# Dense experts: weight splits placed in the attention before, and a reordered opening and close

**Trace summary.** How to read it: one execution, slowest core, us unless ns; L and a number is a source line. 1 busy time by engine, 2 the same in 40 slices (tenths; PEclk the granted TensorE clock), 3 DMA queues, 4 the chain that set the end, 5 groups by cost and what they waited for, 6 DMA issues and landing times.

```text
span 627.1 us, 9063 instructions; the slowest of 8 cores (619.0 to 627.1 us)
## 1 busy us (share of the span) xinstructions
PE 519.0 (83%) x3283; PEld 403.1 (64%) x3283; DVE 440.4 (70%) x809; ACT 334.6 (53%) x697; POOL 120.7 (19%) x151
## 2 busy tenths in 40 slices
PE   2745489178998999998877787997999999989996
PEld 2313278134757999856556543997468857679995
DVE  2378966665757998766699975576486356689985
ACT  0666763522376786457655621653254435677771
POOL 0000000021410000046367723000363215000000
PEclk9956599687999999996567789999899999999999
DMA  8999999899500444400000000397000000014100
GB/s 253 325 348 344 337 348 342 305 332 324 183 2 2 176 177 170 178 5 1 1 0 1 1 0 1 137 314 254 1 2 3 1 2 1 1 27 178 61 1 15
DMA packets 9421, 80.80 MB, mean 129 GB/s; under 512 B 1281, under 2 KB 1826, under 8 KB 2466
## 3 DMA queue, kind: packets, MB, share of 16 engines
q1 hardware_dynamic: 9378, 80.23, 37.5%
HBM read 80.00 MB, written 0.23 MB: 128 GB/s over the span
## 4 chain that ended last, share of the span: by engine, by line
PE 55%; DVE 26%; DMA 5%; ACT 5%; issue 5%; DVEq 1%; POOL 1%; ACTq 0%; SPq 0%; PEldq 0%; POOLq 0%; PEld 0%
PE bank L1649 9%; PE bank L1615 9%; PE bank L310 5%; DMA slot<-in_wte 4%; DVE arena L2568 4%; PE bank L1295 3%; DVE wte_parts L490 3%; PE bank L733 3%; DVE arena L2556 2%; PE bank L1892 2%; PE bank L1888 1%; PE bank L1903 1%; PE bank L1283 1%; PE bank L699 1%; DVEq L2605 1%
## 5 line engine op out<-in xcount | busy, mean ns | idle before, releaser
L310 PE MATMUL bank<-resident 128*128 128x512 bf16 (+1 forms) x318 | 83.8, 397 | 24.3 <-POOL rounded L2195 9.3
L1649 PE MATMUL bank<-split_mem 128*128 128x304 f32 x480 | 74.3, 304 | 7.1 <-DVE split_mem L1770 3.9
L1615 PE MATMUL bank<-split_mem 128*128 128x304 f32 x480 | 75.6, 306 | 1.0 <-ACT wide L1692 1.0
L1649 PEld LDWEIGHTS bank<-split_mem 128*128 128x128 f32 x480 | 69.1, 190 | 8.2 <-issue 4.3
L1615 PEld LDWEIGHTS bank<-split_mem 128*128 128x128 f32 x480 | 69.9, 191 | 1.8 <-ACT wide L1692 1.5
L310 PEld LDWEIGHTS bank<-resident 128*128 128x128 bf16 x318 | 30.1, 102 | 61.5 <-issue 19.9
L462 ACT ACTIVATE slot<-slot 128x896 f32<-128x896 f32 x45 | 42.1, 938 | 13.4 <-DMA slot<-in_wte 13.4
L490 DVE TENSOR_REDUCE wte_parts<-slot 128x3 f32<-128x2688 f32 x12 | 35.3, 2951 | 15.4 <-DMA slot<-in_wte 15.4
L1770 DVE TENSOR_TENSOR split_mem<-wide,split_mem 128x608 fp32r<-128x608 f32 x48 | 37.9, 790 | 9.9 <-ACT split_mem L1681 9.3
L2209 POOL TENSOR_TENSOR arena<-arena 128x608 f32<-128x608 f32 x24 | 35.7, 1487 | 24.7 <-DVE arena L2556 15.5
L2568 DVE TENSOR_TENSOR_SCAN arena<-arena,bank 128x304 f32<-128x304 f32 x48 | 35.0, 771 | 4.0 <-ACT arena L2446 2.1
(11 more groups left out here) (390 smaller groups left out, 1169.0 us busy)
## 6 DMA issues: line engine op xcount, KB each, us to landing
slot<-in_wte SPq DMA_DIRECT2D x27, 1344.0 KB, 16.6
slot<-in_experts SPq DMA_DIRECT2D x24, 1344.0 KB, 7.6
late<-in_late SPq DMA_DIRECT2D x1, 3360.0 KB, 28.0
late<-in_wo SPq DMA_DIRECT2D x1, 1728.0 KB, 17.0
slot<-in_wte SPq DMA_DIRECT2D x3, 448.0 KB, 10.1
rest<-in_rest SPq DMA_DIRECT2D x1, 1281.0 KB, 12.9
arena<-in_patches SPq DMA_DIRECT2D x1, 912.0 KB
arena<-in_w_emb SPq DMA_DIRECT2D x1, 576.0 KB
```

The lines of the kernel that those rows point to most:

```text
L310: nc.tensor.matmul(bank[:, b, first:], constants[:, 0:P], constants[:, first:], start=True, stop=True)
L1615: last = nc.tensor.matmul(bank[:, n % 4, 0:TOKENS], r32(w), r32(x), start=(i == 0), stop=(i == len(pairs) - 1))
L1649: last = nc.tensor.matmul(bank[:, y, 0:TOKENS], r32(w2[:, f, own:own + P]), r32(x), start=(e == 0 and f == 0 and i in (0, 3)), stop=(e == ...
```

**Starting point.**

- device time, median of 3 runs: 626.66 us (625.9 to 628.41)
- the profiled execution: 628.88 us, span of its slowest core 627.1 us
- spans of the eight cores: 619.0 to 627.1 us, mean granted TensorE clock 0.892 to 0.911
- TensorE busy: 519.0 us (83%)
- VectorE busy: 440.4 us (70%)
- ScalarE busy: 334.6 us (53%)
- GpSimd busy: 120.7 us (19%)
- second-half products, L1649: x480, 9% of the chain that ended last
- first-half products, L1615: x480, 9% of the chain
- high part of first weights, L1558, ScalarE: x16, mean 1479 ns
- low part of first weights, L1573, VectorE: x16, mean 1752 ns
- dense layers in the trace: products from 188.1 to 263.9 us and from 545.0 to 620.0 us

**Task.**

```python
h2 = layernorm(x)                       # T x 192, T = 304 on one core
logits = h2 @ gate_w.T + gate_b         # T x 8
top_val, top_idx = top_k(logits, 2)
score = softmax(top_val)
cw = zeros(T, 8).at[arange(T)[:, None], top_idx].add(score)
for e in range(8):
    he = gelu(h2 @ w1[e].T + b1[e], approximate=False)   # T x 768
    ye = he @ w2[e].T + b2[e]                            # T x 192
    out = out + cw[:, e:e + 1] * ye
```

**Modification.** The splits of both weights of expert 0 and of the first weights of expert 1 are issued within and right after the attention (ScalarE after the first copy of the tokens, VectorE ahead of the layernorm), for which the split memory is laid out so that these weights lie above what the attention uses. The four halves of x (high and low part of its first 128 and of its last 64 features) are signalled singly. The warm-up products behind the logits go. Expert 0's first four hidden tiles open with the products that need only the high part of the first 128 features; the logits are turned after two of them. Gates are turned and spread one tile earlier, and the second spread stands behind the first ten products of expert 0's second half. The kept copy of the gates, which only the biases read, moves behind the first two gatings. Expert 0's split is written out, with expert 2's first low part after its second low part; expert 7's second weights are split one piece earlier; the biases' products move ahead of expert 7's second half.

```diff
@@ -152,7 +152,7 @@
 JOIN_FROM = 4
-TURN_GATES_AT, SPREAD_GATES_AT = FT + 2, FT + 3
+TURN_GATES_AT, SPREAD_GATES_AT = FT + 1, FT + 2
 SSM_FIRST = 2
@@ -162,6 +162,7 @@
 OUTPUT_BANK = (7, 0, 1)
+OPENED = 4
 SPARSE_PAIRS = ((0, 1), (2,))
@@ -210,8 +211,8 @@
             pass
+        moe_mem = sb("moe_mem", [P, ARENA + ROUNDED - SPLIT_COLS])
         split_mem = sb("split_mem", [P, SPLIT_COLS])
-        moe_mem = sb("moe_mem", [P, ARENA + ROUNDED - SPLIT_COLS])
         staged = sb("staged", [P, TILES * DIM])
@@ -836,7 +837,7 @@
-            def act(self, act):
+            def act(self, act, following):
                 copies, v_sum, v_in = cnt("tokens_copied", self.g0), cnt("v_sum", self.u0[1]), cnt("v_in", self.u0[1])
@@ -879,6 +880,7 @@
                 copy(0)
+                following.ahead_act(act)
                 value(0, 0)
@@ -1466,7 +1468,6 @@
                                  start=False, stop=True).then_inc(cnt("logit_sum").sem, 1)
-                warm(4, 1)
@@ -1524,13 +1525,11 @@
                 s = Carve(split_mem)
-                self.w1_high, self.w1_low = ([s(P, 2, HIDDEN) for _ in range(2)] for _ in range(2))
-
-                self.w2 = [s(P, FT, 2 * DIM) for _ in range(2)]
                 self.hid_high, self.hid_low = ([s(P, FT, TOKENS) for _ in range(2)] for _ in range(2))
                 self.xa_high, self.xa_low, self.xb = (s(P, TOKENS) for _ in range(3))
-
                 self.select, self.gates_T, self.gates_high = s(P, EXPERTS), s(P, TOKENS), s(P, TILES, EXPERTS)
+                self.w2 = [s(P, FT, 2 * DIM) for _ in range(2)][::-1]
+                self.w1_high, self.w1_low = ([s(P, 2, HIDDEN) for _ in range(2)] for _ in range(2))
                 self.gate_parts, self.fold = c(P, TILES, 3 * EXPERTS), c(P, KB)
@@ -1588,6 +1587,13 @@
                 self.w1_act(act, 0)
+                self.w2_act(act, 0)
+                self.w1_act(act, 1)
+
+            def ahead_dve(self, dve):
+                self.w1_dve(dve, 0)
+                self.w2_dve(dve, 0)
+                self.w1_dve(dve, 1)
@@ -1601,26 +1607,41 @@
+                def part(e, f, products):
+                    n, own = FT * e + f, slice(f * P, (f + 1) * P)
+                    high, low = self.w1_high[e % 2], self.w1_low[e % 2]
+                    pairs = [(high[:, 0, own], self.xa_high), (low[:, 0, own], self.xa_high), (high[:, 0, own], self.xa_low),
+                             (high[:, 1, own], self.xb), (low[:, 1, own], self.xb)]
+                    for i in products:
+                        w, x = pairs[i]
+                        last = nc.tensor.matmul(bank[:, n % 4, 0:TOKENS], r32(w), r32(x), start=(i == 0), stop=(i == len(pairs) - 1))
+                    return last
+
+                def opening():
+                    halves = cnt("x_halves", 4 * q)
+                    pe.wait_ge(w1_low.sem, w1_low.done(0))
+                    pe.wait_ge(halves.sem, halves.done(0))
+                    for f in range(OPENED):
+                        pe.wait_ge(h_ready.sem, h_ready.done(f - 4))
+                        part(0, f, (0, 1))
+                        if f == 1:
+                            self.turn_logits(pe)
+                    pe.wait_ge(halves.sem, halves.done(3))
+                    for f in range(OPENED):
+                        part(0, f, (2, 3, 4)).then_inc(h_sum.sem, 1)
+
                 def first(e, tiles=range(FT)):
...
                         return
-                    high, low = self.w1_high[e % 2], self.w1_low[e % 2]
                     pe.wait_ge(w1_low.sem, w1_low.done(e))
                     for f in tiles:
-                        n, own = FT * e + f, slice(f * P, (f + 1) * P)
-                        pairs = [(high[:, 0, own], self.xa_high), (high[:, 0, own], self.xa_low), (low[:, 0, own], self.xa_high),
-                                 (high[:, 1, own], self.xb), (low[:, 1, own], self.xb)]
+                        n = FT * e + f
                         pe.wait_ge(h_ready.sem, h_ready.done(n - 4))
-                        for i, (w, x) in enumerate(pairs):
-                            last = nc.tensor.matmul(bank[:, n % 4, 0:TOKENS], r32(w), r32(x), start=(i == 0), stop=(i == len(pairs) - 1))
-                        last.then_inc(h_sum.sem, 1)
-                        if n == 1:
-                            self.turn_logits(pe)
+                        part(e, f, range(5)).then_inc(h_sum.sem, 1)
                         if n == TURN_GATES_AT:
...
                             spread_gates(0)
-                            spread_gates(1)
@@ -1652,11 +1673,14 @@
+                def turn_biases():
+                    pe.wait_ge(h_ready.sem, h_ready.done(FT * EXPERTS - 1))
+                    for t in range(TILES):
+                        nc.tensor.matmul(bank[0:ROWS[t], t, 0:DIM], logits_T[:, t * P:t * P + ROWS[t]], self.b2, start=True, stop=False)
+
                 def turn_back():
...
                              for own, y, turned in ((slice(0, KA), self.y_T[0], ident), (slice(KA, DIM), self.y_T[1], self.fold))]
-                    for t in range(TILES):
-                        nc.tensor.matmul(bank[0:ROWS[t], t, 0:DIM], logits_T[:, t * P:t * P + ROWS[t]], self.b2, start=True, stop=False)
                     pe.wait_ge(cnt("acc_in").sem, cnt("acc_in", 2 * q).done(1))
@@ -1664,13 +1688,20 @@
                 self.logits_pe(pe)
-                pe.wait_ge(cnt("x_halves").sem, cnt("x_halves", q).done(0))
-                first(0)
+                opening()
+                first(0, range(OPENED, FT))
                 first(1)
                 for e in range(EXPERTS):
+                    if e == EXPERTS - 1:
+                        turn_biases()
                     for j in range(FT // 2):
                         second(e, j)
-                        first(e + 2, (2 * j, 2 * j + 1))
+                        if e:
+                            first(e + 2, (2 * j, 2 * j + 1))
+                        elif j:
+                            first(2, range(4) if j == 1 else (4, 5))
+                        else:
+                            spread_gates(1)
                     if e + 2 < EXPERTS:
@@ -1681,7 +1712,6 @@
             def act(self, act):
-                self.w1_act(act, 1)
                 self.logits_act(act, self.router_bias)
@@ -1691,19 +1721,14 @@
                                              bias=self.b1[:, n:n + 1]).then_inc(self.h_ready.sem, 1)
+                        if n == OPENED - 1:
+                            act.wait_ge(cnt("exp_in").sem, cnt("exp_in", self.r).done(0))
+                            nc.scalar.activation(self.ex, self.ex, ACT.Tanh, scale=0.5).then_inc(cnt("exp_out").sem, 1)
                         if e and f % 2 and f // 2 < ROUNDED_BY_ACT:
                             self.round_act(act, e - 1, f // 2)
-                        if f == 1 and e >= 3:
+                        if f == 1 and e >= 2:
                             self.w2_act(act, e - 1)
-                    if e == 0:
-
-                        act.wait_ge(cnt("exp_in").sem, cnt("exp_in", self.r).done(0))
-                        nc.scalar.activation(self.ex, self.ex, ACT.Tanh, scale=0.5).then_inc(cnt("exp_out").sem, 1)
-                    if e == 0:
-                        self.w2_act(act, 0)
                     self.w1_act(act, e + 2)
-                    if e == 0:
-                        self.w2_act(act, 1)
                 self.w2_act(act, EXPERTS - 1)
@@ -1715,13 +1740,12 @@
                     xa, xb = x_split[:, 0, :], x_split[0:KB, 1, :]
-                    ch.step(V.tensor_copy(self.xa_high.bitcast(F32R), xa))
-                    ch.step(V.tensor_copy(self.xb[0:KB].bitcast(F32R), xb))
-                    ch.settle()
-                    ch.step(V.tensor_tensor(self.xa_low.bitcast(F32R), xa, self.xa_high, ALU.subtract))
-                    ch.step(V.tensor_tensor(self.xb[KB:].bitcast(F32R), xb, self.xb[0:KB], ALU.subtract))
-                    ch.settle()
-                    dve.sem_inc(cnt("x_halves").sem, 1)
+                    halved = cnt("x_halves", 4 * self.q)
+                    V.tensor_copy(self.xa_high.bitcast(F32R), xa).then_inc(halved.sem, 1)
+                    V.tensor_copy(self.xb[0:KB].bitcast(F32R), xb).then_inc(halved.sem, 1)
+                    dve.wait_ge(halved.sem, halved.done(1))
+                    V.tensor_tensor(self.xa_low.bitcast(F32R), xa, self.xa_high, ALU.subtract).then_inc(halved.sem, 1)
+                    V.tensor_tensor(self.xb[KB:].bitcast(F32R), xb, self.xb[0:KB], ALU.subtract).then_inc(halved.sem, 1)
@@ -1744,7 +1768,35 @@
                     V.tensor_copy(self.gates_T[0:3 * EXPERTS].bitcast(F32R), turned).then_inc(cnt("gates_copied").sem, 1)
-                    V.tensor_copy(logits_T[0:EXPERTS, 0:TOKENS], turned[0:EXPERTS]).then_inc(cnt("gates_copied").sem, 1)
+
+                def keep_gates():
```

(54 more changed lines are left out.)

**Estimate beforehand.** TensorE's products were taken to fill each dense layer's middle, with stalls at both ends. Start 1.2, opening 3 and close 1.5 us, less small losses, left 4.9 us per layer, 9.7 in all: 617.0 us, range 612.5 to 622.0.

**Effect.** Run time went down by 0.81%.

The changed kernel takes 622.11 us in the median of 20 runs, against 627.58 us in 20 runs of the kernel before: ratio 0.9919, 95% interval 0.9905 to 0.9933, about 5.1 us less. One execution of each kernel (640.1 and 673.2 us) fell in a slower state and is left out of the ratio, so that it says 5.1 us where the medians differ by 5.5. The forecast was 617.0 us and 9.7 us less, with a range up to 622.0. The direction was right and the size was nearly twice too large.

A forecast was written before the change was run, and what follows sets the result against it.

The forecast's parts named there:

- start: Logits to first product, each dense layer: first low part out of the way 0.6 us, warm-up gone 0.6 us more.
- opening: First product to first second-half product: splits moved out, expert 0 not behind expert 2's low part; 3 us per layer.
- close: Dense layer's end: low part before first gated piece, biases fill a gap; 1.5 us per layer, bounded by VectorE.
- small losses: Unspecified deductions in each dense layer, after which 4.9 us per layer were to be kept.
- middle: Dense layer from first second-half product to last first-half product: claimed full on TensorE; no gain counted there.
- some 6 us to win, at its two ends: Dense layer: of 75.8 us, some 6 are TensorE stalls or reduced clock, all at the beginning and end.
- a few tenths: Attention: VectorE splits fit in 6.58 us idle; ScalarE's 4.1 us exceed a 3.75 gap by 0.4, losing this.
- strongest objection: VectorE sets dense layers' middle, only 1.2 us per layer remain; conversions or weight transfer delay both attentions 2 us: 628 us.

**Why the prediction had the direction and not the size.**

The measured 5.1 us come from the reordered start, opening and close of the two dense layers. With the reordering alone, the weight splits left where they had been, the kernel took 0.9867 of the time before (0.9784 to 0.9951), and the path through both attentions and dense layers was 4.2 us shorter on cores at full clock. With the splits moved alone no difference in time could be told (0.9978, 0.9947 to 1.0008), and the path was 0.6 us shorter. With both it was 4.8 us shorter. Some 1.1 us per core come on top, because TensorE's granted clock no longer falls to half at the end of the opening; that came with either half of the change. Of these 5.9 us the slowest core, which is what is timed, shows 5.1. Forecast were 9.7 us.

The forecast added up 5.7 us per dense layer (start 1.2, opening 3, close 1.5) and held back 0.8 for small losses. Two of its steps failed most: the close, forecast at 1.5 us per layer, gave 0.5, and the middle of the layer, taken to be full on TensorE and to stay as it was, became 0.85 us longer.

- That the dense layer has some 6 us to win, at its two ends, was read from distances between starts, and the place was right: start, opening and close together gave 3.9 and 3.8 us.
- The close was forecast at 1.5 us per layer and gave 0.5, the largest shortfall of a term. Both parts did what was said: the wait of 1.3 us went, and the biases' products, 1.1 us, filled its place. But the two were added, and a gap that is filled is not saved as well. The last second-half product comes as late as before (10.03 and 9.97 us after the last first-half product). Behind it the biases had run beside VectorE's 0.47 us copy, which now lies open with a wait of 0.57 us. With the biases' products and the last low part put back alone, the close was 0.5 us longer.
- The middle was said to be full on TensorE. It was not: in the kernel before, TensorE already waited 0.61 us ahead of expert 1's second half for the end of VectorE's row of gatings and low parts, and a forecast could have read that. TensorE now comes there earlier and waits 1.03 us. With VectorE's low parts of experts 2 and 3 halved (the last 64 features left out) and TensorE's order untouched, the wait was gone, the middle was 51.03 us, against 51.45 before and 52.30 after, and the kernel took 619.34 us. Of the 0.85 us, 0.60 lie ahead of expert 1's second half (0.42 of them this wait, 0.14 a spread of the gates that moved there). The other 0.25 build up evenly behind; the kernel with the splits moved alone has 0.23 of them without a longer wait, and their cause is open.
- The start was forecast at 1.2 us per layer, half of it from the low part that no longer stands between the layernorm and the halves. The logits to the first product went from 1.8 to 1.1 us, as said. The other half did not come: 0.1 us in the first layer and none in the last. The engines join there, and in the first layer the join ends on TensorE's own warm-up products, 0.3 us after ScalarE's last copy of x (VectorE idles 1.47 us). In the last layer copy and warm-up end together, 1.9 us after VectorE's last work. This is read from the trace; leaving these products out was not tried.
- The opening was forecast at 3 us and gave 2.7 / 2.6 (13.38 to 10.71 and 10.80). The forecast put two causes under one term: splitting work moved out of the opening, and expert 0's second half no longer behind expert 2's low part. The splits moved alone shorten the opening by 1.1 us. The reordering alone shortens it by 1.6 and 1.8; in its timeline the low part of 1.75 us stands behind the one that TensorE waits for, and no longer ahead of it. The share of each single reordering was not measured.
- In the attention "a few tenths" were given to ScalarE, whose 4.1 us exceed a gap of 3.75. In fact ScalarE's conversions cost nothing; 0.65 us per attention were lost where the forecast had seen only room. VectorE's first moved split runs at the same time as GpSimd's last normalization, which took 2.25 us instead of 0.95. With VectorE held until GpSimd was done, the normalization took 0.95 us and the attention its old length, and the splits still fitted. The Trainium skill, page "SBUF — State Buffer", section "Who interferes with whom", says that a VectorE instruction with two inputs in SBUF contends with a GpSimd instruction that reads SBUF; both here are of that kind, and the trace agrees.
- The sum: per layer -0.1 and 0.0 (join), -0.7 (start), -2.7 / -2.6 (opening), +0.85 (middle), -0.5 (close), +0.65 (attention), which is -2.5 and -2.3 us against the forecast -4.9. The 0.8 us held back covered the attention's loss and left almost nothing for the middle's.

What the strongest objection had said, that VectorE and not TensorE sets the middle, was therefore right in part. VectorE's row ends the wait ahead of expert 1's second half in both kernels, and it cost 0.42 us more after the change; it did not take the whole gain.

**What to carry to other kernels.**

Where two engines are both nearly full, time won ahead of a full stretch is kept only as far as the second engine's row of work has moved up too: follow that row to the first instruction that waits for its end, and ask what it would do if the first engine came earlier. Put what the waiting engine needs next ahead of what it needs later; here the reordering alone was worth 4.2 us and the moved work alone 0.6, of 2.1 that it won in the openings. And before work is moved into VectorE's idle time, look at what GpSimd does in the same microseconds: here it cost 0.65 us per attention. When two changes meet in one gap, ask whether the second still has a gap to fill: a wait of 1.3 us and products of 1.1 us put into it gave 0.5 us.

**What was not expected of the hardware.**

- Two cores of the profiled execution were granted 0.81 of full clock from 545 us, late in the opening of the last dense layer, to its end (259 products in 40 us against 289); up to there they had been as fast as the others. Of the 20 timed runs, three had a core at a mean clock of 0.877 to 0.879, and they took 625.62, 626.13 and 626.4 us, against 622.11 in the median. So the slowest of eight cores gains less surely than a typical one. On the two cores ten products took 1.56 us, and 1.39 on a core at full clock, 12% more, where the granted clock was 19% lower.
- In the kernel before, six of eight cores fell to half clock at the end of each opening, behind a stretch in which TensorE had waited for VectorE (1.93 us on core 4 in the first layer, ahead of the second half). The other two cores had waited as long and did not fall. With these waits shortened, 0.71 us after the change and 1.6 and 1.2 us with either half of it alone, no core fell. That the shorter waits are the reason fits this and was not tried apart.
